# Quantised attention times values: two bank pairs for the projection, two for the products, products two tiles behind, stage written out

## What was changed

`b_v`, `V8` get two buffers each, `V` four, and `b_o` two in place of three: the first half of each tile always lies in the first, the second half in the second. TensorE makes the projection of tile g and then the products of tile g-2. VectorE's reduction goes to three tiles behind, and its copy of an odd tile's second half now stands behind the reduction. The loops of ScalarE and VectorE are written out.

```diff
--- before.py
+++ after.py
@@ -2504,104 +2504,83 @@
         my = sb("d_my", [P, NT // 4])
         with ExitStack() as inner:
             sb, psum, sem = memory(nc, inner)
-            V8 = sb("d_V8", [P, INNER], I16)
-            V = sb("d_V", [P, 2, INNER], BF16)
-            b_v = psum("d_bv", (P, 2, 512))
-            b_o = [psum(f"d_bo{i}", (P, 2, 512)) for i in range(3)]
+            V8 = sb("d_V8", [P, 2, INNER], I16)
+            V = sb("d_V", [P, 4, INNER], BF16)
+            b_v = [psum(f"d_bv{i}", (P, 2, 512)) for i in range(2)]
+            b_o = [psum(f"d_bo{i}", (P, 2, 512)) for i in range(2)]
             v_ps, v8_ok, v_ok = sem("d_v_ps"), sem("d_v8_ok"), sem("d_v_ok")
             idle = sb("d_idle", [P, 2])
             idle_ok = sem("d_idle_ok")
             o_ps, oca_ok, ocv_ok, om_ok = sem("d_o_ps"), sem("d_oca_ok"), sem("d_ocv_ok"), sem("d_om_ok")
             block = inner.enter_context(nc.Block())
-
-            def rounds(eng, step, lags):
...
-            def pieces(g, r, pair):
-                return (O[:, ds(g - 1, 1), :, 2 * SQ * pair:2 * SQ * (pair + 1)].rearrange(
+            by_scalar = lambda t: 2 * t - t // 2
+            by_vector = lambda t: t // 2
+
+            def pieces(t, pair):
+                return (O[:, t:t + 1, :, 2 * SQ * pair:2 * SQ * (pair + 1)].rearrange(
                             "p t a (k q) -> p k (t a) q", k=2),
-                        b_o[(2 * (r - 1) + pair) % 3][:, :, 0:8 * SQ].rearrange("p k (a q) -> p k a q", a=8))
+                        b_o[pair][:, :, 0:8 * SQ].rearrange("p k (a q) -> p k a q", a=8))
 
             @block.tensor
             def _(pe):
-                def step(s):
-                    g, r = s.g, s.r
-                    if s.on(0):
-                        wait(pe, v8_ok, g)
+                for g in range(NT + 2):
+                    if g < NT:
+                        wait(pe, v8_ok, g - 1)
                         for i in range(2):
-                            last = nc.tensor.matmul(b_v[:, i, :], HQ[:, ds(g * P, P)],
+                            last = nc.tensor.matmul(b_v[g % 2][:, i, :], HQ[:, g * P:(g + 1) * P],
                                                     WQ[:, 2 * INNER + 512 * i:2 * INNER + 512 * (i + 1)],
                                                     start=True, stop=True)
                         last.then_inc(v_ps, 1)
-                    if s.on(1):
-                        wait(pe, v_ok, g)
+                    if g > 1:
+                        t = g - 2
+                        wait(pe, v_ok, t + 1)
                         for pair in range(2):
-                            n = 2 * (g - 1) + pair - 2
-                            wait(pe, oca_ok, n - n // 4)
-                            wait(pe, ocv_ok, n // 4)
-                            bank = b_o[(2 * (r - 1) + pair) % 3]
+                            wait(pe, oca_ok, by_scalar(t) if pair or t % 2 == 0 else by_scalar(t) - 1)
+                            if pair:
+                                wait(pe, ocv_ok, by_vector(t))
                             for a in range(8):
                                 for odd in range(2):
                                     for k in range(2):
                                         b, h = 2 * pair + k, 2 * a + odd
                                         rows = slice(b * SQ, (b + 1) * SQ)
                                         last = nc.tensor.matmul(
-                                            bank[64 * odd:64 * odd + 64, k, a * SQ:(a + 1) * SQ],
-                                            V[rows, (r - 1) % 2, h * DK:(h + 1) * DK],
-                                            PT[rows, g - 1, h, :],
+                                            b_o[pair][64 * odd:64 * odd + 64, k, a * SQ:(a + 1) * SQ],
+                                            V[rows, t % 4, h * DK:(h + 1) * DK], PT[rows, t, h, :],
                                             start=True, stop=True, tile_position=(b * SQ, 64 * odd))
                             last.then_inc(o_ps, 1)
-
-                for g in range(NT + 1):
-                    step(Step(g, g % 6, NT))
 
             @block.scalar
             def _(act):
                 nc.scalar.activation(warm[:, :], floor_bias[:, :], ACT.Identity)
-
-                def step(s):
-                    g, r = s.g, s.r
-                    if s.on(0):
-                        wait(act, v_ps, g + 1)
-                        wait(act, v_ok, g)
-                        nc.scalar.activation(V8[:, :], b_v[:, :, :].rearrange("p a t -> p (a t)"), ACT.Identity,
-                                             bias=floor_bias[:, :], scale=c("c_qkv")).then_inc(v8_ok, 1)
-                    if s.on(1):
-                        for pair in range(2 - (r - 1) % 2):
-                            wait(act, o_ps, 2 * (g - 1) + pair + 1)
-                            nc.scalar.activation(*pieces(g, r, pair), ACT.Copy).then_inc(oca_ok, 1)
-
-                rounds(act, step, 1)
+                for g in range(NT + 2):
+                    if g < NT:
+                        act.wait_ge(v_ps, g + 1)
+                        wait(act, v_ok, g - 1)
+                        nc.scalar.activation(V8[:, g % 2, :], b_v[g % 2][:, :, :].rearrange("p a t -> p (a t)"),
+                                             ACT.Identity, bias=floor_bias[:, :], scale=c("c_qkv")).then_inc(v8_ok, 1)
+                    if g > 1:
+                        t = g - 2
+                        for pair in range(1 if t % 2 else 2):
+                            act.wait_ge(o_ps, 2 * t + pair + 1)
+                            nc.scalar.activation(*pieces(t, pair), ACT.Copy).then_inc(oca_ok, 1)
 
             @block.vector
             def _(dve):
-                def step(s):
-                    g, r = s.g, s.r
-                    if s.on(0):
-                        wait(dve, v8_ok, g + 1)
-                        wait(dve, o_ps, 2 * (g - 1))
-                        nc.vector.tensor_copy(V[:, r % 2, :], V8[:, :]).then_inc(v_ok, 1)
-                    if s.on(1):
-                        if r % 2 == 0:
-                            wait(dve, o_ps, 2 * g)
-                            nc.vector.tensor_copy(*pieces(g, r, 1)).then_inc(ocv_ok, 1)
-                            wait(dve, ocv_ok, s.twos + 1)
-                        wait(dve, oca_ok, 3 * s.twos + 2 + (r - 1) % 2)
-                        nc.vector.tensor_reduce(mx[:, ds(g - 1, 1)],
-                                                O[:, ds(g - 1, 1), :, :].rearrange("p t a q -> p t (a q)"), AX.X,
-                                                ALU.max, apply_absolute_value=True).then_inc(om_ok, 1)
-
-                rounds(dve, step, 1)
+                for g in range(NT + 3):
+                    if g < NT:
+                        dve.wait_ge(v8_ok, g + 1)
+                        wait(dve, o_ps, 2 * (g - 3))
+                        nc.vector.tensor_copy(V[:, g % 4, :], V8[:, g % 2, :]).then_inc(v_ok, 1)
+                    if g > 2:
+                        t = g - 3
+                        dve.wait_ge(oca_ok, by_scalar(t + 1))
+                        wait(dve, ocv_ok, by_vector(t + 1))
+                        nc.vector.tensor_reduce(mx[:, t:t + 1], O[:, t:t + 1, :, :].rearrange("p t a q -> p t (a q)"),
+                                                AX.X, ALU.max, apply_absolute_value=True).then_inc(om_ok, 1)
+                    if g > 1 and g % 2 and g < NT + 2:
+                        t = g - 2
+                        dve.wait_ge(o_ps, 2 * t + 2)
+                        nc.vector.tensor_copy(*pieces(t, 1)).then_inc(ocv_ok, 1)
 
             @block.gpsimd
             def _(pool):
```

## The program it belongs to

```python
qkv = fq_floor(fq_floor(h) @ fq_round(w_qkv))
q, k, v = jnp.split(qkv, 3, axis=-1)
...
dots = fq_floor(jnp.einsum('bhnd,bhmd->bhnm', q, k) * temp)
attn = fq_floor(jax.nn.softmax(dots, axis=-1))
out = jnp.einsum('bhnm,bhmd->bhnd', attn, v)      # 16 heads of 64
out = out.transpose(0, 2, 1, 3).reshape(B, N, HEADS * DIM_HEAD)
out = fq_floor(fq_floor(out) @ fq_round(w_out))
```

## Where the time went without the edit

| | |
|---|---|
| time, median of 3 runs (lowest to highest) | 2392.89 us (2392.44 to 2394.26) |
| profiled execution: its own time, its span | 2392.67 us, 2390.9 us |
| TensorE, VectorE, ScalarE busy, share of the span | 86%, 68%, 60% |
| the stage: first projection to the end of the last reduction | 1936.00 to 2014.95 us |
| in the stage: a copy of 512 columns by ScalarE, mean | 0.59 us |
| in the stage: start of VectorE's cast to start of its copy behind it | 1971.18 to 1971.52 us |

### Profiler output for the unedited kernel

The page is one execution under the profiler, slowest core; times in us unless marked ns, Lnnn a source line. Parts: engine busy times, 40 slices in busy tenths (PEclk is TensorE's granted clock), DMA queues, the critical chain, the costliest instruction groups (busy, mean ns, idle before and its releaser), DMA issues. The chain is left out here.

```text
span 2390.9 us, 77293 instructions
## 1 busy us (share of the span) xinstructions
PE 2052.2 (86%) x25546; PEld 1548.6 (65%) x25546; DVE 1637.3 (68%) x5609; ACT 1424.0 (60%) x3599; POOL 494.7 (21%) x1142
## 2 busy tenths in 40 slices
PE   5999999988889988999999999995554046799998
PEld 3777777766634677999999999994143024445454
DVE  4888888876764237877877877876988888531310
ACT  4999999986642226555555555554777577432322
POOL 2666666652204710000000000000000110000000
PEclk9999999999989999999999999997988555899999
DMA  3222222210016716455555565551000000100000
GB/s 90 84 81 81 81 81 81 81 54 1 2 27 132 155 38 152 100 124 125 107 124 123 107 125 122 108 118 46 0 1 0 0 2 3 50 5 5 9 4 14
DMA packets 260844, 158.08 MB, mean 66 GB/s; under 512 B 40816, under 2 KB 256768, under 8 KB 258304
## 3 DMA queue, kind: packets, MB, share of 16 engines
q1 hardware_dynamic: 260736, 156.65, 28.1%
HBM read 135.34 MB, written 21.23 MB: 65 GB/s over the span
## 5 line engine op out<-in xcount | busy, mean ns | idle before, releaser
L1204 ACT ACTIVATE c_PR<-c_PR,c_nmx 128x257 f32<-128x257 f32 x512 | 252.7, 496 | 69.4 <-DVE c_nmx L1251 69.4
L1247 DVE CUSTOM_DVE_ANT_0 c_PR<-c_b,c_MB 128x257 f32<-128x257 f32 x512 | 194.9, 423 | 127.7 <-PE c_b L1129 120.9
L693 ACT ACTIVATE a_PR<-a_SM,a_nmx 128x257 f32<-128x257 f32 x512 | 253.3, 498 | 4.0 <-issue 3.6
L1140 PE MATMUL c_b<-c_PT,c_C 32*128 32x128 f32 x8192 | 238.8, 272 | 4.9 <-DVE c_PT L1264 2.1
L1140 PEld LDWEIGHTS c_b<-c_PT,c_C 32*128 32x128 f32 x8192 | 232.2, 187 | 9.3 <-issue 5.6
L1129 PE MATMUL c_b<-c_cT,c_QP 128*128 128x257 f32 x1024 | 230.5, 383 | 0.8 <-ACT c_QP L1197 0.8
L740 DVE CUSTOM_DVE_ANT_0 a_SM<-a_bs,a_MB 128x257 f32<-128x257 f32 x512 | 187.9, 423 | 58.9 <-PE a_bs L563 36.3
L1129 PEld LDWEIGHTS c_b<-c_cT,c_QP 128*128 128x128 f32 x1024 | 191.8, 190 | 31.0 <-issue 1.3
L1264 DVE STREAM_TRANSPOSE c_PT<-c_PR 128x256 f32<-128x256 f32 x512 | 181.3, 412 | 0.0
L1209 ACT ACTIVATE c_OT<-c_b 128x512 f32<-128x512 f32 x128 | 76.4, 597 | 170.1 <-PE c_b L1140 170.1
L1097 POOL TENSOR_TENSOR c_XL<-quarter,c_PR 128x16 f32<-128x16 f32 x128 | 27.7, 216 | 663.6 <-DVE c_PR L1259 663.6
(11 more groups left out here) (503 smaller groups left out, 4744.5 us busy)
## 6 DMA issues: line engine op xcount, KB each, us to landing
c_C<-in_ctx_dram SPq DMA_DIRECT2D x512, 128.0 KB, 3.1
a_C<-in_ctx_dram SPq DMA_DIRECT2D x128, 128.0 KB, 2.2
ctxT_dram<-a_cT SPq DMA_DIRECT2D x128, 128.0 KB, 2.0
f_RWB<-f_rw_dram SPq DMA_DIRECT2D x32, 512.0 KB, 10.2
c_cT<-ctxT_dram SPq DMA_DIRECT2D x128, 128.0 KB, 3.2
a_MK<-in_mask_Bx1xSxS_bk_dram SPq DMA_DIRECT2D x128, 32.1 KB, 1.9
X<-in_x_dram SPq DMA_DIRECT2D x4, 512.0 KB, 6.1
g_h<-in_L_ffn_h_w_dram SPq DMA_DIRECT2D x2, 1024.0 KB, 6.8
```

The costliest lines, as they stand in the source:

```text
L693: nc.scalar.activation(PR[:, 1 - par, hg, :], SM[:, 1 - par, hg, :], ACT.Exp, bias=nmx[:, 1 - par, hg:hg + 1], accum_out=den[:, 1 - par, h ...
L1140: last = nc.tensor.matmul(banks[:, h, 0:P], C[rows, b, kb, :], PT[rows, b, kb, :, :], start=(kb == 0), stop=(kb == NKB - 1), tile_position ...
L1204: nc.scalar.activation(PR[:, b, hg, :], PR[:, b, hg, :], ACT.Exp, bias=nmx[:, b, hg:hg + 1], scale=SCALE, accum_out=den[:, b, hg:hg + 1]). ...
L1247: nc.vector.tensor_tensor_reduce(PR[:, b, hg, :], banks[:, hg, 0:SK], MB[:, :], 1.0, NEG1, ALU.add, ALU.max, mx[:, b, hg:hg + 1]).then_inc ...
```

## Expected

The ScalarE-TensorE loop on the projection's one bank pair was taken as the bound, then a two-tile loop through VectorE: 6.4 us more, less 2.5 at the start, plus 2.7 at the end, about 6.5; 2399.3 us, between 2389 and 2402.5.

## Timing with the edit

| | before | after |
|---|---|---|
| time, median (lowest to highest), 7 runs each | 2394.26 us (2392.42 to 2397.47) | 2399.35 us (2398.44 to 2401.71) |
| profiled execution: its own time, its span | 2392.67, 2390.9 us | 2398.44, 2396.7 us |
| stage: first weight load of the projection to the first instruction behind the stage | 1935.95 to 2015.28, 79.33 us | 1935.62 to 2021.57, 85.95 us |

What follows compares the result with a forecast made beforehand.

Steps and rivals of the forecast that it cites:

- 14 loops: Two-tile loops through VectorE's cast, reduction and copy, TensorE and ScalarE: 5.15 us against 4.69 now, 14 x 0.46 = 6.4 us more.
- the two projections ahead at the start: Start of the stage: making two projections ahead wins some 2.5 us.
- the longer end: End of the stage: products two tiles behind and the last reduction three behind lose some 2.7 us.
- From the end of VectorE's copy to TensorE's next weight load: In the new loop: TensorE starts about 0.05 us after VectorE has copied the second half out.
- half a tile's products: In the new loop: TensorE makes them in 0.45 us, and only then the next projection.
- The way from ScalarE's eviction to the next odd cast: In the new loop: 1.34 us from the eviction's start to the next odd tile's cast.
- the overlaps of VectorE's three instructions: In the new loop: neighbours on one engine overlap by up to 0.1 us, so 5.25 was taken as 5.15.
- The strongest way to the other side: TensorE's clock rises to 2.4 GHz; the loop falls by 0.7 to 4.45 us, kernel near 2389 us; chance of faster 0.16.
- TensorE would be less dense: In the stage: TensorE, busy 58 of 75 us, gets less dense in the new loop, so its clock stays 1.2 GHz.
- Writing the loops out: ScalarE's and VectorE's loops in the stage: writing them out changes nothing that the rows show as a wait.
- ScalarE alone: In the stage: 1.2 us plus one and a half copies of 0.59 a tile, 4.2 us for two tiles, no limit.

## Review

### Why the kernel became slower, and why the prediction was right

The kernel went from 2394.26 to 2399.35 us. **Cause:** the change removes one loop and closes a longer one. Before, ScalarE and TensorE took turns on the one bank pair of the projection, 4.68 us for two tiles. After, the projection has two pairs, but the products have two in place of three, so each half of a tile's products waits for the same half of the tile before to be copied out; for every second tile VectorE makes that copy, and the change puts it behind a reduction of 1.2 us. TensorE, working in order, makes the next projection only after those products. The trace shows the loop closed at 5.15 us for two tiles.

- **The loop runs through the reduction.** With the copy put ahead of the reduction and nothing else undone the kernel took 2388.0 us, 11 us less than as changed and 6 less than before. With the reduction in the loop doubled it took 2418.0 us and the period became 6.28 us, by 1.13 more, one reduction. With as many reductions added where the loop does not pass it took 2401.1 us, and the period was still 5.15.
- **The order alone is not harmful.** In the kernel before, with three product pairs and its loops written out, the reduction ahead of the copy took 2393.7 us against 2394.0: nothing. There the products also stood one tile behind and the projection had one pair, with its own loop of 4.67 us for two tiles. Which of these differences takes the harm away was not separated by a run. The program points to the third product pair, since with it the banks that VectorE has copied are wanted again not for the same half of the next tile but for the first half of the one behind it, after one more projection; this is argued, not shown.
- **The sizes.** The prediction summed 14 loops at 5.15 against 4.69 us to 6.4 us, took off 2.5 for the two projections ahead at the start, added 2.7 for the longer end, and came to 6.5 us more. Measured between fourth cast and last: 72.19 against 65.46 us, 6.7 more; up to the fourth cast 6.71 against 9.50, 2.8 less; behind the last cast 7.05 against 4.37, 2.7 more; in all 6.6 us for the stage. The kernel's median rose by 5.1 and its profiled span by 5.8, as the rest of the program came out 0.8 us shorter, which no term stood for. That the forecast of 2399.3 us lies within 0.1 us of the measured 2399.35 is luck: it started from 2392.9 us for the kernel before, 1.4 under its later median of 2394.3, and its rise of 6.4 us was 1.3 more than the measured 5.1.
- **Four terms inside the loop were off and cancelled.** From the end of VectorE's copy to TensorE's next weight load it took 0.05 us, measured 0.11; half a tile's products 0.45 us, measured 0.58 up to the following projection (half of the time of a run of 64 was too little for a run of 32). The way from ScalarE's eviction to the next odd cast came out at 1.24 us, not 1.34, and the overlaps of VectorE's three instructions at 0.18 us, not 0.1. Two terms were too small by 0.19 us together and two too large by 0.18, so that the path of the loop was right but the exact 5.15 us is luck too. The 0.05 us had no row behind it.
- **The clock.** The strongest way to the other side was that TensorE's clock would rise to 2.4 GHz. It stayed at 0.50 of full speed, 1.2 GHz, through the stage. The prediction expected that because TensorE would be less dense. It is, but by less than the rows say: they have it busy for 54 of 85 us where it had been for 58 of 75, but 30 projection matmuls are missing from them. With the 8.9 us of unexplained idle time just before the projection matmuls that are there, it comes to about 63 of 85 us (an estimate). With the copy put ahead of the reduction the rows alone have it busy for 54 of 75 us, and the clock stayed at 0.50 as well.
- **Writing the loops out** was said to change nothing. Alone, it took 2392.1 us, ratio to the kernel before 0.9992 (0.9982 to 1.0001).
- **ScalarE alone** was put at 4.2 us for two tiles and called no limit. At 5.15 us it is none; with the copy ahead of the reduction it is close to one, busy for 3.87 of 4.02 us.

What stays open: with the copy ahead of the reduction the loop should have run at 4.03 us, and half of its periods did; the others lasted up to 5.4 us, and 6 us of the expected 16 did not come. They hold nine stops of TensorE, 6.8 us, inside runs of products with nothing to wait for. That the supply of instructions is the cause is argued from the places of the stops in the code and from the packets of the instruction queue, both in the last section; no run took it away.

### What to carry to other kernels

When a bank is taken from one rotation to give another a second one, trace both loops before trusting the gain: the shared resource's consumer may sit behind a long instruction on an in-order engine, and the new loop then carries that instruction's full time. Where an engine holds both a copy that frees a bank and work that nobody waits for, the copy goes first: here that was worth 11 us. To tell a loop from a busy engine, add the same work in the loop and beside it: here it made the stage 18 us longer against 2.

### What the runs showed of the hardware

TensorE can stop within straight-line code though the program has it wait for nothing there. It did so nine times, 0.3 to 1.4 us each, in the kernel with the copy ahead, which went through a tile in about 2.0 to 2.7 us, once in the changed kernel at 2.6 us a tile, and never in the kernel before at 2.34.

The stops stand at fixed places of the code. Of the stage's 2048 product matmuls, 286, 408, 530, 1020, 1264, 1508, 1753, 1875 and 2001 lie before the nine stops, and 1020 before the one stop of the changed kernel, as before the one stop of each kernel with extra reductions. A distance of 122 products has 122 weight loads and eight instructions of two projections with it, 252 in all; between the last two stops, where no projection is left, lie 126 products with 126 weight loads, 252 again. The distances of 244, 245 and 490 products are about two and four times 122. The transfers of the stage in the kernel with the copy ahead, 1937 to 2012 us (packets, MB, share of 16 engines):

```profile
q8 instruction: 17, 0.28, 1.7%
```

That is about 16 KB a packet, one in every 4.4 us. Each of the nine stops ends 1.2 to 1.6 us after the end of one of these packets: the first packet in question ends at 1947.81 and the products go on at 1949.05. The Trainium skill, "Advanced Engine Details and Errata", section ISA Cache, gives a line of the instruction cache as 16 KB or 256 instructions. The packet's size and the places of the stops agree with that. That a late line is what stops the engine, no run here shows. The rate at which instructions are used cannot be the whole of it, since the kernel before never stopped at 2.34 us a tile while the changed kernel stopped once at 2.6.
